# Attention block on one core: the first image's loads and sums moved within the preparation of the weights

**Profiler page.** The page is one execution under the profiler, slowest core; times in us unless marked ns, Lnnn a source line. Parts: engine busy times, 40 slices in busy tenths (PEclk is TensorE's granted clock), DMA queues, the critical chain, the costliest instruction groups (busy, mean ns, idle before and its releaser), DMA issues.

```text
span 1899.0 us, 25717 instructions
## 1 busy us (share of the span) xinstructions
PE 1879.4 (99%) x9995; PEld 984.2 (52%) x9995; DVE 1238.8 (65%) x2397; ACT 901.7 (47%) x1194; POOL 627.9 (33%) x402
## 2 busy tenths in 40 slices
PE   8999999999999999999999999999999999999999
PEld 3644546455464644546445464554646445464454
DVE  6776766757566666765767667575666667657462
ACT  5553544635455353554635445354553535546251
POOL 2514234232343314334132343313433143341320
PEclk9999999999999999999999999999999999999999
DMA  4044250633506135171442506235071351615224
GB/s 177 23 85 138 42 153 28 127 96 56 167 8 158 58 67 156 23 167 34 90 133 45 150 29 137 85 60 162 13 159 52 67 155 24 166 34 95 84 45 111
DMA packets 350841, 173.66 MB, mean 91 GB/s; under 512 B 274920, under 2 KB 340480, under 8 KB 350720
## 3 DMA queue, kind: packets, MB, share of 16 engines
q1 hardware_dynamic: 350672, 172.02, 37.4%
q10 hardware_dynamic: 48, 0.01, 0.0%
HBM read 71.32 MB, written 33.55 MB: 55 GB/s over the span
## 4 chain that ended last, share of the span: by engine, by line
PE 92%; ACT 3%; DVE 3%; issue 3%; DMA 0%; ACTq 0%; DVEq 0%
PE bank L1038 30%; PE bank L1040 30%; PE bank L1039 30%; ACT top L447 2%; ACT uu L468 1%; DVE tmp L723 1%; PE bank L1153 0%; DVE st L645 0%; DVE top L736 0%; DVE xl L702 0%; PE bank L1181 0%; DMA vrow<-in_L_conv_proj_b 0%; DVE mid L762 0%; DVE bl L933 0%; DVE bl L937 0%
## 5 line engine op out<-in xcount | busy, mean ns | idle before, releaser
L1039 PE MATMUL bank<-ptl,uu 128*128 128x512 f16 x1024 | 388.1, 379 | 0.0
L1040 PE MATMUL bank<-pth,uu 128*128 128x512 f16 x1024 | 388.1, 379 | 0.0
L1038 PE MATMUL bank<-pth,uu 128*128 128x512 f16 x1024 | 388.1, 379 | 0.0
L1038 PE MATMUL bank<-xh,top 128*128 128x512 f16 x896 | 339.5, 379 | 0.5 <-DVE top L736 0.5
L1040 PE MATMUL bank<-xh,top 128*128 128x512 f16 x896 | 339.6, 379 | 0.0
L1039 PE MATMUL bank<-xl,top 128*128 128x512 f16 x896 | 339.6, 379 | 0.0
L354 POOL TENSOR_TENSOR top<-top 128x512 f32<-128x512 f32 x30 | 61.0, 2033 | 608.1 <-ACT top L415 608.1
L1038 PE MATMUL bank<-bh,xh 128*128 128x257 f16 x896 | 245.5, 274 | 2.2 <-DVE mid L762 1.6
L1040 PE MATMUL bank<-bh,xl 128*128 128x257 f16 x896 | 245.2, 274 | 0.0
L1039 PE MATMUL bank<-bl,xh 128*128 128x257 f16 x896 | 244.8, 273 | 0.0
L811 DVE SCALAR_TENSOR_TENSOR mid<-tmp,rsc,mid 128x1024 f16<-128x1024 f32 x128 | 179.0, 1408 | 45.5 <-ACT mid L497 45.5
(11 more groups left out here) (178 smaller groups left out, 2762.0 us busy)
## 6 DMA issues: line engine op xcount, KB each, us to landing
ob<-in_x SPq DMA_DIRECT2D x128, 256.0 KB, 3.6
out<-ob SPq DMA_DIRECT2D x128, 256.0 KB, 3.3
xs<-in_x SPq DMA_DIRECT2D x15, 2048.0 KB, 8.9
pth<-in_L_conv_qkv_w SPq DMA_DIRECT2D x8, 256.0 KB, 6.1
xs<-in_x SPq DMA_DIRECT2D x4, 512.0 KB, 7.8
pth<-mid SPq DMA_TRANSPOSE x128, 3.3
ptl<-mid SPq DMA_TRANSPOSE x128, 3.3
ptl<-in_L_conv_proj_w SPq DMA_DIRECT2D x1, 1024.0 KB, 10.3
```

Of the source, the lines that this page charges most:

```text
L1038: mm(dst, wh, mh, start=(start and k == 0), stop=False, skip_group_check=True)
L1039: mm(dst, wh, ml, start=False, stop=False, skip_group_check=True)
L1040: ins = mm(dst, wl, mh, start=False, stop=(stop and k == n - 1), skip_group_check=True)
```

**Timings so far.**

| What | us |
|---|---|
| median of three runs | 1904.28 |
| the profiled execution's own time | 1900.83 |
| its span | 1899.0 |
| TensorE busy in the span | 1879.4 (99%) |
| VectorE busy | 1238.8 (65%) |
| ScalarE busy | 901.7 (47%) |
| GpSimd busy | 627.9 (33%) |
| scale of A written by VectorE (L885) | 32.94 to 33.17 |
| the first image's eight sums on VectorE (L891 to L897) | 33.32 to 38.97 |

**Reference program.**

```python
hn = _group_norm(x, gamma, beta)                      # 32 groups, eps 1e-5
qkv = einsum('bchw,oc->bohw', hn, qkv_w) + qkv_b
q, k, v = split(qkv, 3, axis=1)                       # each to (b, 1024, 512)
attn = softmax(einsum('bnc,bmc->bnm', q, k) / sqrt(512))
out = einsum('bnm,bmc->bnc', attn, v)
out = einsum('bchw,oc->bohw', out, proj_w) + proj_b
return x + out
```

**Change tried.** All of it concerns the first image and the weights. The image's four loads go ahead of the third pair of weight tiles. The group means move from the fourth matmul of A's third row of tiles to the point before its first, and the group variances to the point before its second. ScalarE normalises the first half of the image before it reads A's banks, and the second half before it reads the projection's. VectorE does the sums of the first half ahead of A's maxima, and those of the second between the maxima and the turned maximum. The turn of the maxima on TensorE stands ahead of the second weight product instead of inside it, and the spread of the scale one matmul earlier. In the stages t and u of the first image GpSimd, ScalarE and VectorE take other orders.

```diff
@@ sync
             weights(1)
-            first_image(0)
-            first_image(1)
+            for c in range(CT):
+                first_image(c)
             weights(2)
-            first_image(2)
-            first_image(3)
             weights(3)
@@ gpsimd, per image
-                for kind, i in (FRONT_0 if b[1] == 0 else FRONT):
+                for kind, i in FRONT:
@@ scalar, before the first image
+            x_norm(b0, 0)
             for t in range(CT):
                 act.wait_ge(set_full, t + 1)
                 a.activation(at32[:, t, :], bank[t % MB][:, :], ACT.Copy).then_inc(at_read, 1)
...
-            x_norm(b0, 0)
+            x_norm(b0, 1)
             for t in range(CT):
                 act.wait_ge(set_full, CT + t + 1)
                 a.activation(w_pt[:, t, :], bank[(CT + t) % MB][:, :], ACT.Copy).then_inc(wpt_read, 1)
-            x_norm(b0, 1)
             x_high(b0, 0, 0)
+            x_high(b0, 1, 0)
             act.wait_ge(a_sums, 4)
             act.wait_ge(a_scale, 1)
             a_high(0)
             act.wait_ge(vec_full, 1)
             b_tile(0)
-            x_high(b0, 1, 0)
             x_high(b0, 0, 1)
             x_high(b0, 1, 1)
-            b_tile(1)
-            b_tile(2)
+            for t in range(1, CT):
+                b_tile(t)
@@ scalar, first image
                 t_first(b, 0)
                 if b[1] == 0:
-                    b_tile(3)
                     a_high(1)
...
-                t_high(b, 1, 1)
+                if b[1] > 0:
+                    t_high(b, 1, 1)
                 u_first(b, 3)
                 u_high(b, 2)
                 u_shift(b, 2)
+                if b[1] == 0:
+                    t_high(b, 1, 1)
@@ vector, before the first image (x_sums is the same function, moved up)
             norm_c(b0)
+            x_sums(0)
             for t in range(CT):
                 dve.wait_ge(at_read, t + 1)
                 v.tensor_reduce(am4[:, t:t + 1], at32[:, t, :], axis=AX.X, op=ALU.max,
...
                             apply_absolute_value=True).then_inc(am_ready, 1)
+            x_sums(1)
             dve.wait_ge(am_turned, 1)
...
-            x_sums(0)
-            x_sums(1)
             a_low(0)
             x0_low()
@@ vector, per image
                     out_shift()
-                    t_low(b, 0, 1)
                 for k in range(3):
                     u_part(b, 0, k)
-                if not first:
-                    t_low(b, 0, 0)
+                t_low(b, 0, 1 if first else 0)
                 u_part(b, 0, 3)
...
-                    if first and j < 3:
-                        t_low(b, 1, j - 1)
-                    if not first and j > 1:
+                    if j > 1:
                         t_low(b, 1, j - 2)
@@ tensor
-                    if b[1] == 0 and r == 0 and p == 7:
+                    if b[1] == 0 and r == 0 and p == 6:
                         pe.wait_ge(b_sq, CT)
                         mm(ps_small[:, 96:96 + CT], ones[:, :], bsq[:, :], start=True, stop=True).then_inc(bm_full, 1)
...
-                    if o == CT - 2 and t == CT - 1:
+                    if o == 2 and t == 0:
                         group_means(b0)
-                    if o == CT - 1 and t == 1:
+                    if o == 2 and t == 1:
                         group_vars(b0)
...
+            pe.wait_ge(am_ready, 1)
+            nc.tensor.transpose(bank[1][0:3, 0:P], am[:, :], ident[:, :]).then_inc(am_turned, 1)
             pe.wait_ge(wv_in, 16)
...
-                    if t == 0 and o == 1:
-                        pe.wait_ge(am_ready, 1)
-                        nc.tensor.transpose(bank[1][0:3, 0:P], am[:, :], ident[:, :]).then_inc(am_turned, 1)
-                    if t == 0 and o == 3:
+                    if t == 0 and o == 2:
                         pe.wait_ge(am_diag, 1)
```

More of the change, by code:

```diff
@@ L863, in _, with x_sums @@
             norm_c(b0)
+            def x_sums(p):
+                f = xf(p)
+                wait(dve, xf_done, CT, b0, 2 * p + 2)
+                v.tensor_tensor(f[:, 5, :], f[:, 2, :], f[:, 3, :], ALU.subtract).then_inc(x_sum, 1)
+                wait(dve, x_sum, 8, b0, 4 * p + 1)
+                v.tensor_tensor(f[:, 3, :], f[:, 3, :], f[:, 0, :], ALU.subtract).then_inc(x_sum, 1)
+                wait(dve, x_sum, 8, b0, 4 * p + 2)
+                v.tensor_tensor(f[:, 4, :], f[:, 2, :], f[:, 3, :], ALU.subtract).then_inc(x_sum, 1)
+                wait(dve, x_sum, 8, b0, 4 * p + 3)
+                v.tensor_tensor(f[:, 6, :], f[:, 4, :], f[:, 1, :], ALU.subtract).then_inc(x_sum, 1)
+            x_sums(0)
             for t in range(CT):
@@ L886, in _ @@
             link(v.tensor_scalar(esc[:, :], si[:, 0:1], sg[:, 0:1], None, ALU.mult))
[L888 to L897, removed]
             def a_low(r):
@@ L969, in one @@
                 if not first:
-                    for k in range(2):
+                    for k in range(3):
                         t_part(b, 1, k)
                     t_low(b, 0, 1)
-                    for k in range(2, 5):
+                    for k in range(3, 5):
                         t_part(b, 1, k)
```

**Estimate beforehand.** The prediction took TensorE to bound every image after the first 90 us, as before. The start's terms, 3 - 1.6 - 0.5 + 0.5 = +1.4 us, gave about 1905.5 us, range 1899.5 to 1910.5 us.

**Effect.** Change in run time: -0.25%.

The changed kernel takes 1897.03 us in the median of nine runs (1895.0 to 1898.55). The kernel before, run beside it, took 1900.80 us in the median of nine (1900.24 to 1905.15). The ratio is 0.9975, with a 95% interval of 0.9965 to 0.9986: faster by 4.8 us (2.7 to 6.7 us); the medians differ by 3.8 us, inside that interval.

A forecast was written before the change was run, and what follows sets the result against it.

The forecast's parts named there:

- The change acts only on the first 90 us; after that TensorE bounds every image as before: Whole kernel: only the first 90 us change; afterwards TensorE sets each image's time as before, so later images add no term.
- The image's loads don't hold the statistics: First image: VectorE runs eight statistics back to back from 12.55 us; earlier loads leave the group means no earlier than 17.90 us.
- TensorE idles some 3.5 us at the group means: First image: TensorE reaches the group means' matmul near 14.4 us and idles some 3.5 us, where it idled 0.8 us.
- The longer idle time there may bring a half clock, some 0.5 us in the mean: After the idle time at 14.4 us: TensorE may run at half clock, costing some 0.5 us in the mean.
- The second weight product waits a microsecond for the scale and ends near 48 us; stage t starts there, 3 us late: First image: second weight product, another microsecond behind VectorE's sums, ends near 48 us, not 42.68; stage t starts 3 us late.
- A half clock in stage t vanishes with the idle time ahead of it and returns 1.6 us, the end of stage u 0.5 us: First image: without 2.28 us idle before stage t its half clock goes, returning 1.6 us; stage u's end returns about 0.5.
- +1.4 us for the start: Sum of the first image's terms: 3 - 1.6 - 0.5 + 0.5 = +1.4 us, a slowdown.
- The base of 1904.28 us: Time of the kernel before, a median of three runs, on which the forecast of about 1905.5 us stood.
- The rival that the prediction named: First image: sums off the scale's path, half clocks gone, stall absorbed, about 1899 us; faster by over 0.2% had chance 0.12.

**Why the prediction was wrong.**

The main cause of the outcome: in each of the 15 later images TensorE had waited for a PSUM bank that VectorE read late (for the third sum of stage t's second row), behind a split of the first row into its low half that nobody waited for yet. The change puts the read ahead of that split. With that edit alone, on the kernel before, the later images took 1760.3 us instead of 1766.8 us, and the whole kernel 0.9973 of its time (0.9962 to 0.9983); with all the other edits and without that one it took 1.0005 (0.9996 to 1.0015).

- **"The change acts only on the first 90 us; after that TensorE bounds every image as before."** This is the step that failed. Two lines of the change, which move the third sum, lie in the branch for all images but the first, and they were overlooked. TensorE was busy 99% of the span, and that hid 15 gaps of 0.43 us, 6.5 us in all. The page of the kernel before showed them: its group of the stage's matmuls had 6.2 us of idle time, 3.9 us of it released by L723, the sum that these lines move. The Trainium skill, page "PSUM — Partial Sum Buffer", section "Engine vs sequencer instructions", says that VectorE's queue is strictly first in, first out. The trace agrees: the operands of the third sum were there 5.4 us after the row's start (648.64 - 643.25 in the changed kernel), and the kernel before ran it 7.5 us after it (650.43 - 642.97), behind the low half.
- **The image's loads don't hold the statistics.** Right: VectorE's eight statistics run back to back in the changed kernel too, from 13.46 us with no idle time.
- **TensorE idles some 3.5 us at the group means.** Right in kind and size: 3.26 us. They stand three matmuls (six passes) sooner, as the forecast's 14.4 us were counted, and not the four that it names. TensorE reached them at 15.65 us (18.91 - 3.26); in the trace of the same kernel with only the third sum put back behind the low half, whose beginning is the same, it reached them at 14.5 us.
- **The longer idle time there may bring a half clock, some 0.5 us in the mean.** Too small: A's product ran at 0.53 of the clock from 20.4 to 24.0 us, where the kernel before had 1.00 from 17.9 to 25.0 us. Its 14 passes from 20.35 us took 7.95 us; at 0.45 us each they take 6.3 us, so 1.7 us.
- **The second weight product waits a microsecond for the scale and ends near 48 us; stage t starts there, 3 us late.** Too short: the wait was 1.75 us, close to the 1.8 us that two of the sums ahead of the scale took beyond their 0.69 us each, beside GpSimd's additions. The product ended near 51.2 us, and stage t started at 51.08 us, 6.1 us late. Of the 3.1 us missing, 1.7 us are a half clock inside that product (13.98 us for passes that took 12.28 us at full clock); the rest is its later start. With only the third sum put back, the same beginning ran the product at full clock but started it later, and stage t came at 50.50 us.
- **A half clock in stage t vanishes with the idle time ahead of it and returns 1.6 us, the end of stage u 0.5 us.** The first came out: the longest matmul of stage t's kind lasted 634 ns before and 379 ns after. Its reason is only half borne out: three executions had the same 2.28 us of idle time ahead of stage t, and the half clock followed in two, in the kernel before (0.52) and with the low half one step earlier (0.50 from 48.7 to 52.0 us), but not with the third sum alone moved ahead (1.00 from 49 to 52 us). The second was too small. Between the starts of stages u and s the kernel before took 91.0 - 68.3 = 22.7 us and the changed one 92.4 - 72.7 = 19.7 us. Gone are a wait of TensorE of 1.55 us at 90.37 us, for a bank that VectorE read late, behind a low half that had waited for ScalarE, and a second half clock, at the start of stage u (0.53 from 69.8 to 73.4 us before, 1.00 in all of stage u after), that the sum had not counted.
- **+1.4 us for the start.** Close, by errors that cancelled: the traces show +2.0 us up to the first output tile, and the runs with all edits but the third sum's lie between -0.8 and +2.9 us. It was one of two terms; the other, -6.5 us, was missing.
- **The base of 1904.28 us.** It was the median of three runs; nine gave 1900.80 us. So 3.5 us of the 8.5 us between forecast and result are the base, and 5.0 us are the change. On the lower base the range would have held 1897.03 us, and the failed step would be the same.

The rival that the prediction named (about 1899 us, all from the start) had the side right and the place wrong.

**What to carry to other kernels.**

Before costing a change, list for every edit how often it runs: an edit in a loop's branch is worth 15 times its trace, one ahead of the loop once. At 99% busy, go to the idle column of the bounding engine's groups and see whether a releaser there is an instruction that the change moves. On an in-order engine, place what frees an accumulator that TensorE needs next ahead of work that nobody waits for yet.

**What the runs showed of the hardware.**

- The same beginning does not take the same time in each execution. Three kernels share the beginning of the kernel before (that kernel, the one with the third sum alone moved ahead of the low half, and the one with the low half one step earlier), and their first output tile started at 127.6, 132.1 and 131.3 us. In the two later ones four-column operations of VectorE (two and one of them) stood beside a GpSimd addition. Timeline of the kernel before, then of the kernel with the third sum moved:

```profile
11.76 0.24 DVE L856 TENSOR_SCALAR gamx<-vcol,sc 128x4 f32<-128x4 f32 x1
...
12.03 0.23 DVE L857 TENSOR_SCALAR betx<-vcol,sc 128x4 f32<-128x4 f32 x1
...
13.40 2.50 POOL L368 TENSOR_TENSOR vec<-vec,tmp 128x512 f32<-128x512 f32 x2 [1.43 <-ACT tmp L510]
```

```profile
12.08 2.49 POOL L368 TENSOR_TENSOR vec<-vec,tmp 128x512 f32<-128x512 f32 x2 [1.31 <-ACT tmp L510]
...
12.50 0.88 DVE L856 TENSOR_SCALAR gamx<-vcol,sc 128x4 f32<-128x4 f32 x1
...
13.41 1.19 DVE L857 TENSOR_SCALAR betx<-vcol,sc 128x4 f32<-128x4 f32 x1
...
14.88 4.84 DVE L645 BATCH_NORM_STATS2 st<-xs 128x6 f32<-128x512 f32 x8
```

  0.24 and 0.23 us became 0.88 and 1.19 us, 1.6 us of the 2.3 us by which the statistics began later. The second ended at 14.60 us, as GpSimd's two additions did (12.08 + 2.49 = 14.57 us). The Trainium skill, page "SBUF — State Buffer", section "SBUF: two separate sides", tells of a port pair that GpSimd and certain instructions of VectorE lock against each other for a whole instruction; these rows agree with it. One execution of the kernel before is therefore no base for a difference of 2 us in the beginning.
- A half clock costs by where it falls. In the changed kernel it fell on 3.8 us of dense passes of the second product (0.55 granted) and cost 1.7 us; with the group means and variances back at their old place it fell on 29 to 36 us, where TensorE had only 3.02 us of work.
